# A graph attention layer: softmax keys made on the chip, one norm map, q in fp32, one-hot matrices shared by two engines, V stored two units at a time

## What was changed

The two norms are worked out from one set of statistics and applied in one map. q is kept in fp32 and taken with fp32 one-hot matrices, where it was split into three bf16 parts. The softmax keys are no longer written to memory and read back 8 rows at a time for each of 16 chunks; they are spread, transposed and copied on the chip at the start of the score phase, and one column is moved by a short transfer at its end. The score phase stores the V rows of two units in one transfer. In the gather phase ScalarE makes three of a group's four one-hot matrices and VectorE the fourth.

```diff
             sp.wait_ge(laid, 1)
-            sp.dma_start(a.keys_d[0:1, 1:1 + STEPS_UP * P].rearrange("o (c p e) -> p (o c) e", p=P, e=P),
-                         key_g[:]).then_inc(keys_out, 16)
-            sp.dma_start(a.keys_d[0:1, 0:1], pad[:]).then_inc(keys_out, 16)
             sp.dma_start(a.rel_d.rearrange("o (c p e) -> p (o c) e", p=P, e=P), relb_g[:]).then_inc(keys_out, 16)
-            sp.wait_ge(keys_out, 48)
+            sp.wait_ge(keys_out, 16)
...
-            for part in g.q:
-                nc.gpsimd.memset(part[:, WINDOWS:, :], 0.0).then_inc(zeroed, 1)
-            pool.sem_inc(q_split, 2)
-            with pool.Fori(0, HALF) as i:
-                for u in range(2):
-                    w = i * 2 + u
-                    hi, mid, lo = (part[:, bass.ds(w, 1), :].rearrange("p o d -> p (o d)") for part in g.q)
-                    pool.wait_ge(hi_ready, w + 1)
-                    nc.gpsimd.tensor_tensor(rest[:, u, :], q32[:, u, :], hi, ALU.subtract).then_inc(rest_ready, 1)
-                    pool.wait_ge(mid_ready, w + 1)
-                    nc.gpsimd.tensor_tensor(lo, rest[:, u, :], mid, ALU.subtract).then_inc(q_split, 1)
-            pool.wait_ge(zeroed, 3)
+            nc.gpsimd.memset(g.q[:, WINDOWS:, :], 0.0).then_inc(zeroed, 1)
+            pool.wait_ge(zeroed, 1)
...
-            variances(nc, link, st, tmp, var_ready)
+            total, apart, root, var = (tmp[:, n, :] for n in range(4))
+            link(nc.vector.tensor_tensor(total, st[:, :, 1], st[:, :, 4], ALU.add))
+            link(nc.vector.tensor_tensor(apart, st[:, :, 1], st[:, :, 4], ALU.subtract))
+            link(nc.vector.tensor_tensor(var, st[:, :, 2], st[:, :, 5], ALU.add))
+            link(nc.vector.tensor_scalar(var, var, 1.0 / D, None, ALU.mult))
+            link(nc.vector.tensor_tensor(apart, apart, apart, ALU.mult))
+            link(nc.vector.scalar_tensor_tensor(var, apart, 0.25, var, ALU.mult, ALU.add))
+            nc.vector.tensor_scalar(root, var, EPS, None, ALU.add).then_inc(var_ready, 1)
             dve.wait_ge(root_ready, 1)
-            scales(nc, link, tmp, g.mv0, mv_ready)
-            with dve.Fori(0, HALF) as i:
-                for u in range(2):
-                    w = i * 2 + u
-                    dve.wait_ge(normed, w + 1)
-                    nc.vector.bn_stats(st[:, bass.ds(w, 1), :], xs[:, bass.ds(w, 1), :]).then_inc(stats, 1)
-            dve.wait_ge(stats, WINDOWS)
-            variances(nc, link, st, tmp, var_ready)
+            rstd, shift = g.mv0[:, 0, :], g.mv0[:, 1, :]
+            link(nc.vector.reciprocal(rstd, root))
+            link(nc.vector.scalar_tensor_tensor(shift, total, -0.5, rstd, ALU.mult, ALU.mult))
+
+            link(nc.vector.tensor_tensor(apart, rstd, rstd, ALU.mult))
+            link(nc.vector.tensor_tensor(apart, apart, var, ALU.mult))
+            nc.vector.tensor_scalar(root, apart, EPS, None, ALU.add).then_inc(var_ready, 1)
             dve.wait_ge(root_ready, 2)
-            scales(nc, link, tmp, g.mv1, mv_ready)
+            link(nc.vector.reciprocal(root, root))
+            link(nc.vector.tensor_tensor(g.mv1[:, 0, :], rstd, root, ALU.mult))
+            nc.vector.tensor_tensor(g.mv1[:, 1, :], shift, root, ALU.mult).then_inc(mv_ready, 1)
...
-                    dve.wait_ge(q_split, w + 1)
-                    nc.vector.tensor_tensor(q32[:, u, :], qk_ps[u][:, 0:D], bqkv[:, 0:D], ALU.add).then_inc(q32_ready, 1)
...
-            act.wait_ge(mv_ready, 1)
-            with act.Fori(0, HALF) as i:
-                for u in range(2):
-                    w = i * 2 + u
-                    nc.scalar.activation(xs[:, bass.ds(w, 1), :], xs[:, bass.ds(w, 1), :], ACT.Identity,
-                                         bias=g.mv0[:, 1, bass.ds(w, 1)],
-                                         scale=g.mv0[:, 0, bass.ds(w, 1)]).then_inc(normed, 1)
             act.wait_ge(var_ready, 2)
             nc.scalar.activation(tmp[:, 2, :], tmp[:, 2, :], ACT.Sqrt).then_inc(root_ready, 1)
-            act.wait_ge(mv_ready, 2)
+            act.wait_ge(mv_ready, 1)
...
-        onehotT = t.sb("onehotT", [P, 2, UNIT, P], bf16)
+        onehotT = t.sb("onehotT", [P, 2, UNIT, P])
...
-            for quarter in range(4):
-                load_trips(quarter * TRIPS // 4, (quarter + 1) * TRIPS // 4)
-                for c in range(quarter * CHUNKS // 3, min((quarter + 1) * CHUNKS // 3, CHUNKS)):
-                    sp.dma_start(g.gap[c * HEADS:(c + 1) * HEADS, :],
-                                 bcast(a.keys_d[0:1, c * CHUNK:c * CHUNK + CHUNK + 1], [HEADS, CHUNK + 1])).then_inc(keys_in, 16)
-            sp.wait_ge(keys_in, 16 * CHUNKS)
+            load_trips(0, TRIPS)
+
+            sp.wait_ge(keys_copied, KEY_BATCHES)
+            sp.dma_start(g.gap[HEADS:P, 0:1], g.gap[0:P - HEADS, CHUNK:CHUNK + 1]).then_inc(keys_in, 16)
+            sp.wait_ge(keys_in, 16)
...
-                    pool.wait_ge(v_out[p], i * 16 + 16)
+                    pool.wait_ge(v_out[p // 2], i * 16 + 16)
...
+            keys = g.rel[:, 0:STEPS].rearrange("p (c j) -> p j c", c=CHUNKS)
+            for b in range(KEY_BATCHES):
+                if b >= 2:
+                    dve.wait_ge(keys_turned, b - 1)
+                nc.vector.tensor_copy(key_rows[:, b % 2, :].rearrange("p (j c h) -> p j c h", j=4, h=HEADS),
+                                      bcast(keys[:, 4 * b:4 * b + 4, :][:, :, :, None], [P, 4, CHUNKS, HEADS])).then_inc(keys_laid, 1)
...
-                rows_landed(act, k_in, i, p)
-                act.dma_start(v_units[:, bass.ds(n, 1), :, :].rearrange("p o s d -> p (o s) d"),
-                              k[:, p, :, D:2 * D]).then_inc(v_out[p], 16)
+                if p % 2 == 1:
+                    rows_landed(act, k_in, i, p - 1)
+                    rows_landed(act, k_in, i, p)
+                    act.dma_start(v_units[:, bass.ds(n - 1, 2), :, :].rearrange("p o s d -> p (o s) d"),
+                                  k[:, p - 1:p + 1, :, D:2 * D].rearrange("p o s d -> p (o s) d")).then_inc(v_out[p // 2], 16)
...
+            for b in range(KEY_BATCHES):
+                act.wait_ge(keys_turned, b + 1)
+                nc.scalar.copy(g.gap[:, 1 + b * 512:1 + (b + 1) * 512], spread_ps[b % 2][:]).then_inc(keys_copied, 1)
...
-                        for part in range(3):
-                            last = nc.tensor.matmul(q_ps[p % 2][:, s * D:(s + 1) * D], onehotT[:, p % 2, s, :],
-                                                    g.q[part][:, bass.ds(win, 1), :].rearrange("p o d -> p (o d)"),
-                                                    start=(part == 0), stop=(part == 2))
+                        last = nc.tensor.matmul(q_ps[p % 2][:, s * D:(s + 1) * D], onehotT[:, p % 2, s, :],
+                                                g.q[:, bass.ds(win, 1), :].rearrange("p o d -> p (o d)"),
+                                                start=True, stop=True)
...
+            for b in range(KEY_BATCHES):
+                pe.wait_ge(keys_laid, b + 1)
+                if b >= 2:
+                    pe.wait_ge(keys_copied, b - 1)
+                for j in range(4):
+                    last = nc.tensor.transpose(spread_ps[b % 2][:, j * P:(j + 1) * P],
+                                               key_rows[:, b % 2, j * P:(j + 1) * P], g.ident[:])
+                last.then_inc(keys_turned, 1)
+            pe.wait_ge(keys_copied, KEY_BATCHES)
...
-                    for s in range(UNIT):
+                    for s in range(BY_ACT):
                         nc.scalar.activation(far[:, r % 2, s, :], g.iota_row[:], ACT.Abs, bias=place[:, r, s:s + 1],
                                              scale=-1.0).then_inc(far_ready, 1)
 
                     act.wait_ge(summed, j + 1)
-                    act.wait_ge(far_ready, (j + 1 + RING) * UNIT)
-                    nc.scalar.activation(onehot[:, r, :, :], far[:, r % 2, :, :], ACT.Relu,
+                    act.wait_ge(far_ready, (j + 1 + RING) * BY_ACT)
+                    nc.scalar.activation(onehot[:, r, 0:BY_ACT, :], far[:, r % 2, :, :], ACT.Relu,
...
+            def pick(j, r):
+
+                dve.wait_ge(placed, j + 1)
+                dve.wait_ge(summed, j + 1)
+                nc.vector.tensor_scalar(onehot[:, r % RING, BY_ACT, :], g.iota_row[:], place[:, r % RING, BY_ACT:UNIT], None,
+                                        ALU.is_equal).then_inc(picked, 1)
...
+                        pick(j + 1, r + 1)
                         weigh(i, j + 1, r + 1)
                     add(j, r, wins[r])
...
                     pe.wait_ge(selected, j + 1)
+                    pe.wait_ge(picked, j + 1 + RING)
                     pe.wait_ge(weighted, j + 1)
...
+            g.q = g.r1[:, 0:TABLE_WINDOWS * D].rearrange("p (w d) -> p w d", d=D)
```

More of the change, by code:

```diff
@@ L92, in setup_phase @@
         relb_g = t.sb("relb_g", [P, SCOLS, P], bf16)
-        pad = t.sb("pad", [1, 1])
         windows = t.sb("windows", [P, 8, TABLE_WINDOWS])
@@ L150, in _ @@
```

(48 more changed lines are left out.)

## The computation

```python
xn = _layernorm(_layernorm(x), ln1_g, ln1_b)
q, k, v = ((xn @ W + b).reshape(n, H, DH) for W, b in qkv)   # n = 6250, H = 8, DH = 32
ep = ef @ We + be                                            # 100000 x 64 -> 100000 x 32
scores = jnp.einsum('ehd,ehd->eh', q[dst], k[src] + ep[:, None, :]) * scale * ew[:, None]
m = segment_max(scores, dst)
ex = jnp.exp(scores - m[dst])
out = segment_sum((ex / segment_sum(ex, dst)[dst])[:, :, None] * v[src], dst)
x = x + alpha * (out.reshape(n, D) @ Wo + bo)
```

## Where the time went without the edit

| what | value |
|---|---|
| time, median of 3 | 3177.9 us |
| the profiled execution, its own time | 3172.27 us |
| its span in the profile | 3170.4 us |
| mean granted clock of TensorE | 0.818 |
| busy: PE, DVE, ACT, POOL | 2353.6, 1726.1, 1259.2, 1376.9 us |
| moved by the DMA engines | 601.02 MB |

### Profiler output for the unedited kernel

The page is one execution under the profiler, slowest core; times in us unless marked ns, Lnnn a source line. Parts: engine busy times, 40 slices in busy tenths (PEclk is TensorE's granted clock), DMA queues, the critical chain, the costliest instruction groups (busy, mean ns, idle before and its releaser), DMA issues. The chain is left out here.

```text
span 3170.4 us, 50911 instructions
## 1 busy us (share of the span) xinstructions
PE 2353.6 (74%) x10583; PEld 1752.3 (55%) x10584; DVE 1726.1 (54%) x2281; ACT 1259.2 (40%) x2835; POOL 1376.9 (43%) x1681
## 2 busy tenths in 40 slices
PE   0896665676687567622999999899999830699997
PEld 0454443443454344412666766568888830588886
DVE  7555665666676476788777777553333330122221
ACT  2442322222232232302999999433333323233332
POOL 2346775777677577700344444100000027344444
PEclk8896776767655676756999999999999755799999
DMA  5128999999999999991888888510000522244443
GB/s 134 66 83 273 343 341 274 340 341 305 318 341 340 262 340 341 341 221 45 250 252 253 251 253 252 151 53 17 20 17 19 175 72 104 60 70 69 70 68 56
DMA packets 480216, 601.02 MB, mean 190 GB/s; under 512 B 51550, under 2 KB 414001, under 8 KB 479939
## 3 DMA queue, kind: packets, MB, share of 16 engines
q0 software_dynamic: 87952, 247.12, 26.7%
q1 hardware_dynamic: 282284, 244.60, 26.5%
q10 hardware_dynamic: 109959, 109.07, 9.9%
HBM read 428.51 MB, written 172.12 MB: 189 GB/s over the span
## 5 line engine op out<-in xcount | busy, mean ns | idle before, releaser
L578 POOL DMA_INDIRECT x_or_keys<-kv_table,k_stage x832 | 786.6, 945 | 313.0 <-issue 228.0
L706 PE MATMUL q_ps<-r,onehotT 128*128 x1664 | 456.4, 376 | 89.7 <-ACT onehotT L640 89.5
L983 PE MATMUL sum_ps<-v_rows,onehot_v 128*128 128x264 f32 x1984 | 474.9, 392 | 60.0 <-ACT onehot_v L919 53.7
L983 PEld LDWEIGHTS sum_ps<-v_rows,onehot_v 128*128 128x128 f32 x1984 | 362.4, 190 | 172.3 <-ACT onehot_v L919 97.8
L597 DVE TENSOR_TENSOR x_or_keys<-x_or_keys,ep_ps 128x1024 f32<-128x1024 f32 x208 | 253.5, 1219 | 366.5 <-DMA x_or_keys<-kv_table,k_stage 350.3
L646 ACT COPY k_stage<-src 128x4 int32 x204 | 39.4, 193 | 768.4 <-DVE x_or_keys L597 752.6
L914 ACT ACTIVATE far_v<-iota_row,place_v 128x128 bf16<-128x128 f32 x992 | 314.0, 387 | 49.8 <-POOL place_v L932 28.9
L689 PE MATMUL ep_ps<-we,ef 128*128 128x64 f32 x832 | 181.2, 357 | 194.1 <-DVE x_or_keys L597 175.3
L945 DVE TENSOR_TENSOR v_rows<-v_rows 128x1024 f32<-128x1024 f32 x248 | 303.2, 1223 | 38.7 <-DMA v_rows<-v_by_step 25.7
L706 PEld LDWEIGHTS q_ps<-r,onehotT 128*128 128x128 bf16 x1664 | 218.7, 134 | 174.1 <-issue 105.4
L706 PE MATMUL q_ps<-q_lo,onehotT 128*128 x832 | 314.0, 377 | 0.0
(11 more groups left out here) (256 smaller groups left out, 3515.4 us busy)
## 6 DMA issues: line engine op xcount, KB each, us to landing
v_rows<-v_by_step SPq DMA_DIRECT2D x248, 512.0 KB, 4.4
v_by_step<-x_or_keys ACTq DMA_DIRECT2D x208, 512.0 KB
ef<-in_ef_t SPq DMA_DIRECT2D x832, 32.0 KB
slots_table<-zeros SPq DMA_DIRECT2D x2, 7196.0 KB, 49.5
x_m<-slots_table SPq DMA_DIRECT2D x56, 257.0 KB, 2.7
x_or_keys<-kv_table,k_stage POOLq DMA_INDIRECT x832
kv_table<-x_or_keys SPq DMA_DIRECT2D x50, 256.0 KB, 2.0
expert_w<-in_E SPq DMA_DIRECT2D x2, 4096.0 KB, 19.9
```

What stands on the lines that cost most here:

```text
L578: nc.gpsimd.indirect_dma_start(out=k[:, p, s, :], out_offset=None, in_=a.kv_d, in_offset=bass.IndirectOffsetOnAxis(ap=stage[:, p, s:s + 1] ...
L706: last = nc.tensor.matmul(q_ps[p % 2][:, s * D:(s + 1) * D], onehotT[:, p % 2, s, :], g.q[part][:, bass.ds(win, 1), :].rearrange("p o d -> ...
L983: last = nc.tensor.matmul(sum_ps[r][:, 0:ACC], onehot[:, r, s, :], v[:, r, s, :], start=(s == 0), stop=(s == UNIT - 1))
```

## Measured

The kernel now needs 0.8% more time.

The changed kernel takes 3201.99 us (median of 20 runs, 3188.10 to 3223.81), the kernel before 3177.02 us (20 runs, 3161.56 to 3196.03). The ratio is 1.008, with a 95% interval of 1.0057 to 1.0103: the change made the kernel slower, by about 25 us, less than one per cent. The profiled execution took 3200.31 us, its span is 3198.1 us against 3170.4 us.

What follows compares the result with a forecast made beforehand. The prediction took DMA transfers to pace the score pass, with GpSimd nearly full, and TensorE to pace the second V pass after the change. It summed 3178 - 63 + 10 - 28 - 30 + 15 to about 3082 us, range 3025 to 3150.

Steps and rivals of the forecast that it cites:

- The key loads, which interrupted the score pass: Score pass: the stretches lost to loading keys, 55 us plus an estimated 8 for the last load, all go.
- The work ahead of the score pass: Before the first unit of the score pass: minus 28 us for the norm, plus 10 us for making keys.
- The norm's extra map: Before TensorE's first window: the norm's first map over 50 windows, 24.7 us busy, goes with its statistics, minus 28 us.
- Making the keys on the chip: Ahead of the first unit: thirteen short rounds, estimated 20 us, half hidden behind the first sixteen gathers, plus 10 us.
- q in fp32 instead of three bf16 parts: Score pass: about 0.85 us more TensorE work a unit at the low clock, taken as hidden.
- the prediction's worry, TensorE at its limit: Score pass at clock 0.53: TensorE, busy 81.5 of 100 us, reaches the edge of five microseconds a unit with fp32 q.
- The paired stores: Score pass: two gather buffers are held until both units land, so GpSimd waits now and then, plus 15 us.
- The gather phase: Second pass over V: a quarter of ScalarE's one-hot matrices on VectorE lets TensorE set the pace, minus 30 us.

## Looking back

### Why the prediction was wrong

The prediction was a gain of 96 us, 3082 us with a range of 3025 to 3150. The measured change is a loss of 25 us (ratio 1.008). Two terms of the sum failed: the joined stores of V cost 91 us where 15 were put down, and sharing the one-hot matrices of the gather phase lost 20 us where a gain of 30 was put down.

**The key loads, which interrupted the score pass, in the sum at 63 us: right.** In the kernel before, three stretches of 20 us in the score pass finished zero, one and zero units where four are usual. The changed kernel finishes three or four there. With one store per unit of V rows again, everything else kept, the score pass takes 1041.6 us against 1099.9 before, 58 us less.

**The work ahead of the score pass, in the sum at 28 less 10 us: right in direction, too small.** The first add comes 34.5 us earlier. The norm's extra map gave 24 us of the 28: VectorE takes up q of the first window at 73.1 instead of 97.3 us. From there to the last window the node phase became 13 us shorter (137.6 us instead of 150.6), which the prediction had not in its sum; splitting q into three parts on ScalarE and GpSimd stood in that stretch and is gone, though no run takes it out alone. Making the keys on the chip, forecast at 10 us, cost 2.7 us net: the time from the last window of the node phase to the first add grew from 13.1 us (247.9 to 261.0) to 15.8 us (210.7 to 226.5). The first gather starts at 215.0 us, while VectorE's key copies run from 214.3 to 223.8 us.

**q in fp32 instead of three bf16 parts, forecast as hidden: right.** TensorE did work longer, and VectorE's wait for it rose from 5.0 to 50.8 us. But with q in fp32 and single stores the pass ran at 341 GB/s and 20 units in 100 us, exactly the pace of before. The granted clock was 0.78 over that pass, where it had been 0.67 in the kernel before; the prediction's worry, TensorE at its limit, was worked out from a stretch at 0.53.

**The paired stores (the V rows of two units in one transfer), in the sum at 15 us: the term that decided the outcome, mis-sized six times over.** Their mechanism was named correctly: they hold two gather buffers until both units have landed, and GpSimd has no slack. But "now and then" at 15 us was a guess, not worked out; they cost 91. GpSimd needs 0.95 us for a gather and stands 0.30 us before the next, 1.25 us for each of eight, 10.0 us for a pair of units, and the transfers need the same 10 us. With single stores it keeps that up: its waits for a store are never over 0.3 us. With the pair, the ring of four buffers is really one of two: two units are being gathered while two wait for a transfer of 1 MB, which takes 6.7 us from issue to landing, and that starts only when the second unit is there. Each pause of GpSimd is lost for good. It waited 87.8 us for stores between 300 and 1300 us, the transfers fell from 341 to 309 GB/s, and 100 us held 18 units instead of 20. With the store of one unit put back, and nothing else, the kernel took 3115.91 us, 0.9771 of the kernel before; the paired store put alone into the kernel before took it to 3285.27 us, 1.0279. In the pass of the changed kernel it costs 91 us (1133.1 against 1041.6). **That is the main cause of the outcome: without the paired stores the change is a gain of 2.3%.** A run with two separate stores, both started after the second unit had landed, lies between (3149.12 us, a pass of 1081.9 us): 40 us come from the late start of the first store, 51 us from freeing both buffers by one large transfer.

The Trainium skill, "DMA: Bandwidth & Descriptors", section Bandwidth, advises to batch transfers to at least 1 MiB. The store went from 512 KB to 1 MB, and for this place the trace disagrees: the pass moved 341 GB/s with the small stores and 309 with the large ones, as what counted was when a store frees its buffers. The Trainium skill, "DMA: Bandwidth & Descriptors", section Queues, rings and completion order, says that each DMA engine takes turns between the queues that have work; that fits a store of 1 MB that takes 6.7 us beside the gathers, but no run here shows the turns.

**The gather phase, in the sum as a gain of 30 us: wrong in sign.** The step was that TensorE waited 53.7 us for ScalarE's one-hot matrices, so a quarter of them taken off ScalarE would be won until VectorE came close. The phase took 540.0 us instead of 519.6. With all four matrices back on ScalarE it took 519.7 us and the kernel 1.0008 of before. The step that failed is the reading of that wait: ScalarE was not what held TensorE back. Of the 53.7 us, 17.7 are one wait ahead of the phase's first sum. The others only bear ScalarE's name. In the kernel before, each of the 65 further waits ends 0.10 us after VectorE has weighed the next rows, and ScalarE's matrices were ready before that, in the usual case 0.4 us before. VectorE has to add the last sum, to pause for half a microsecond once a round of four groups, and to weigh the next rows, 2.2 us in all where one of TensorE's sums is 1.9; that leaves TensorE idle for 0.66 us in the round. A matrix on VectorE lengthens just this sequence by 0.2 us (it takes 0.28 us, partly overlapping its neighbours). That makes the gap with the pause longer and opens another where there was none: in the changed kernel TensorE waits about 0.84 and 0.23 us in a round, and its idle time in the phase rose from 60.0 to 81.9 us, 21.9 us for a phase that is 20.4 us longer. A second matrix made on VectorE, which nobody reads, added another 23.5 us.

With the matrix left out of VectorE and only three made by ScalarE, the phase was expected 53 us shorter and still took 535.8 us. That looks as if VectorE's matrix cost only 4 us. But in that kernel TensorE starts 0.25 to 0.29 us after the weighing has ended, and not 0.10, at each of 115 waits. By an estimate from these rows that is 17 us or a little more, and it covers the 16 us by which the phase is longer than in the kernel before.

**What stays open.** Why TensorE starts 0.15 us later in the kernel without VectorE's matrix, and whether VectorE's pause of half a microsecond is the reading of the next windows' numbers, no run settles.

The Trainium skill, "Perfetto Trace Analysis", section Identifying Performance Opportunities, reads a gap that repeats on the engine that should be saturated as a possible lack of buffers. For GpSimd in the score pass the trace agrees: the gap returns 58 times in about 91 pairs of units, and it goes when the buffers come free singly.

### What to carry to other kernels

Where an engine issues without a pause and just keeps up, every wait put in front of it is added to the time: work out the round trip of a buffer (issue, landing, store, free) against the ring before the stores are joined, as joining two slots halves the ring. Judge a joined transfer by when it frees its source, not by its rate. And the name that a profile gives to a wait for several engines can be wrong: before work is moved off the engine that it names, find in the timeline which of them finished just before the wait ended. Here the work was moved onto the very engine that was late.

### What the runs showed of the hardware

The granted clock of TensorE in the score pass was higher with the fp32 matmuls. The kernel before, and the one with fp32 q and single stores, over most of their score pass:

```profile
290.00:1320.00 1030.00, 705.04 (x3323) 449.50 (x3322) 677.01 (x584) 293.16 (x585) 734.57 (x778) 0.67 1.01 325
```

```profile
290.00:1250.00 960.00, 732.11 (x2500) 501.02 (x2498) 669.55 (x578) 289.67 (x578) 725.53 (x768) 0.78 1.02 341
```

At 0.67 TensorE was busy 68% of the time, at 0.78 with the longer matmuls 76%. Part of the low clock before stood in the stretches that the key loads left idle (0.50 at 500 and 1060 us), but with the paired stores alone, q in bf16 and the key loads kept, it was 0.64 as well, and with everything changed 0.75. Over the stretches of 100 us that no key load touches it read 0.53 to 0.74 in the kernel before and 0.76 to 0.80 in the other. So the fp32 matmuls cost less than their length at the low level of 1.2 GHz. No run changes q alone, so that they raise the clock is argued and not shown.

GpSimd's subtraction on 128 x 4 numbers takes 0.2 us alone and 1.0 us when it falls beside VectorE's weighing of 128 x 1024:

```profile
1701.37 0.20 POOL L933 TENSOR_TENSOR place_v<-rel,first_key 128x4 f32 x1 [0.39 <-issue]
1701.62 1.23 DVE L946 TENSOR_TENSOR v_rows<-v_rows 128x1024 f32<-128x1024 f32 x1 [0.37 <-DMA v_rows<-v_by_step]
...
1703.75 1.23 DVE L946 TENSOR_TENSOR v_rows<-v_rows 128x1024 f32<-128x1024 f32 x1
1703.98 1.05 POOL L933 TENSOR_TENSOR place_v<-rel,first_key 128x4 f32 x1 [0.41 <-issue]
```

In the last two lines it starts during the weighing and ends with it, at 1705.0 us.

A first gather that had to wait for a store starts 0.8 to 0.9 us after the store's landing (62 late starts from 300 to 1200 us in the changed kernel). The round trip of a buffer is longer than the transfer by that much.
